# One broadcast compare in place of four for the high one-hots of a graph kernel

## The diff under test

The four compares of a unit with a scalar per partition become one compare of two tensors. The result lies with the four bins interleaved (element, then bin) in place of one bin behind the other, as the low one-hots already do. Both inputs are broadcast: the numbers 0 to 245 repeat four times each, and the four bin values are repeated 246 times. TensorE reads the high one-hots, its moving operand, with a step of four elements. `UB` is 4 and `HB` is 245.

```diff
@@ build, TensorE
                 lo = hot[:, u % 4, 0:P * UB].rearrange("p (w k) -> p w k", k=UB)
-                hi = hot[:, u % 4, P * UB:(P + HB + 1) * UB].rearrange("p (k w) -> p k w", k=UB)
+                hi = hot[:, u % 4, P * UB:(P + HB + 1) * UB].rearrange("p (w k) -> p w k", k=UB)
                 to = psum_unit(u)
                 for k in range(UB):
-                    last = t.matmul(to[:, k, :], lo[:, :, k], hi[:, k, 0:HB], start=True, stop=True)
+                    last = t.matmul(to[:, k, :], lo[:, :, k], hi[:, 0:HB, k], start=True, stop=True)
                 last.then_inc(A["built"], 1)
@@ hot_unit, VectorE
-                for k in range(UB):
-                    o = P * UB + k * (HB + 1)
-                    last = v.tensor_scalar(hot[:, u % 4, o:o + HB + 1], iota_hi[:, :],
-                                           cell_hi[:, bass.ds(b + k, 1)], None, ALU.is_equal)
-                last.then_inc(A["hot"], 1)
+                v.tensor_tensor(out=hot[:, u % 4, P * UB:(P + HB + 1) * UB].rearrange("p (w k) -> p w k", k=UB),
+                                in0=iota_hi[:, :].unsqueeze(2).to_broadcast([P, HB + 1, UB]),
+                                in1=cell_hi[:, bass.ds(b, UB)].unsqueeze(1).to_broadcast([P, HB + 1, UB]),
+                                op=ALU.is_equal).then_inc(A["hot"], 1)
```

## The program it belongs to

```python
# 6250 nodes with 128 features, 106250 edges (src, dst), sorted by dst
h = relu(layernorm(x))
for W_l, W_r, b in two_layers:                 # the two SAGE layers
    agg = segment_sum(h[src], dst) / max(count(dst), 1)
    h = relu(agg @ W_l + h @ W_r + b)
x = x + h
h = relu(layernorm(x))                         # the edge layer
m = segment_sum(relu(concat(h[dst_or_src]) @ W_interact + b_i), src) / 4
x = x + h + relu((h + m) @ W_update + b_u)
```

## Baseline

| what | us |
|---|---|
| median of the runs | 1951.91 |
| the profiled execution | 1950.13 |
| its span | 1948.3 |
| VectorE busy | 1491.7 |
| TensorE matmul busy | 1701.8 |
| the 1024 high compares, L1561 (mean 352 ns) | 281.7 |
| the 1024 build matmuls, L1079 (mean 284 ns) | 161.3 |
| the 256 evictions, L886 (mean 1271 ns) | 321.9 |

### Its profile

The page is one execution under the profiler, slowest core; times in us unless marked ns, Lnnn a source line. Parts: engine busy times, 40 slices in busy tenths (PEclk is TensorE's granted clock), DMA queues, the critical chain, the costliest instruction groups (busy, mean ns, idle before and its releaser), DMA issues.

```text
span 1948.3 us, 45392 instructions
## 1 busy us (share of the span) xinstructions
PE 1701.8 (87%) x16724; PEld 1461.4 (75%) x16724; DVE 1491.7 (77%) x5509; ACT 1038.3 (53%) x2022; POOL 1166.6 (60%) x1152
## 2 busy tenths in 40 slices
PE   1605777999999988999999956999999999999998
PEld 1503544777777765777777655999999999999998
DVE  7959999999999922666763455788877877778776
ACT  1725544766666642000000054878777777777776
POOL 3262999366656302455663017777777777777775
PEclk9956999999999999999999987999999999999999
DMA  3005522546454566566666413343444334444442
GB/s 96 1 1 151 206 87 86 199 140 229 156 208 170 177 268 204 203 249 240 242 237 221 152 47 76 109 119 103 111 115 112 109 103 121 111 107 109 121 108 71
DMA packets 135014, 276.47 MB, mean 142 GB/s; under 512 B 21160, under 2 KB 82393, under 8 KB 134794
## 3 DMA queue, kind: packets, MB, share of 16 engines
q1 hardware_dynamic: 98427, 201.82, 30.0%
q0 software_dynamic: 34784, 71.17, 14.0%
q10 hardware_dynamic: 1584, 0.59, 0.1%
HBM read 192.26 MB, written 84.45 MB: 142 GB/s over the span
## 4 chain that ended last, share of the span: by engine, by line
PE 38%; DVE 29%; POOL 13%; issue 12%; DMA 4%; ACT 2%; DVEq 1%; SPq 1%; POOLq 0%
PE ps L1093 17%; DVE hot L1561 11%; POOL cells L796 7%; PE ps L1247 6%; PE ps L1240 5%; PE ps L1258 4%; DVE hot L1555 4%; POOL cell_lo L796 3%; POOL cell_hi L796 3%; DMA cells<-b_rows,work 2%; PE ps L1126 2%; DVE keys L1623 2%; DVE hrow L1582 1%; DVE keys L1622 1%; DVE share L1689 1%
## 5 line engine op out<-in xcount | busy, mean ns | idle before, releaser
L1093 PE MATMUL ps<-slab,table 128*128 128x320 bf16 x4704 | 688.6, 301 | 2.5 <-DVE table L1770 2.4
L1093 PEld LDWEIGHTS ps<-slab,table 128*128 128x128 bf16 x4704 | 461.0, 98 | 168.1 <-DVE table L1770 2.9
L886 ACT ACTIVATE slab<-ps 128x980 bf16<-128x980 f32 x256 | 321.9, 1271 | 237.9 <-PE ps L1079 237.4
L796 POOL DMA_INDIRECT cells<-b_rows,work x336 | 320.6, 954 | 102.2 <-issue 94.2
L1247 PE MATMUL ps<-slab 125*128 125x128 bf16 x5496 | 356.8, 219 | 0.3
L1247 PEld LDWEIGHTS ps<-slab 125*128 125x128 bf16 x5496 | 333.2, 98 | 4.7 <-DVE slab L1851 0.8
L1240 PE MATMUL ps<-table 125*128 125x128 f32 x1800 | 316.6, 285 | 1.7 <-DVE table L1845 1.7
L987 ACT ACTIVATE lnw<-iota_w,keys 128x125 f32<-128x125 f32 x900 | 289.8, 389 | 1.6 <-POOL slab L787 1.6
L1561 DVE TENSOR_SCALAR hot<-iota_hi,cell_hi 128x246 bf16<-128x246 bf16 x1024 | 281.7, 352 | 0.0
L1240 PEld LDWEIGHTS ps<-table 125*128 125x128 f32 x1800 | 249.3, 192 | 1.9 <-issue 1.9
L756 POOL DMA_INDIRECT hot<-t_rows,pairs x160 | 168.7, 1054 | 126.8 <-PE ps L1126 83.9
(11 more groups left out here) (291 smaller groups left out, 2286.6 us busy)
## 6 DMA issues: line engine op xcount, KB each, us to landing
slabs_d<-slab SPq DMA_DIRECT2D x16, 3920.0 KB, 14.5
slab<-slabs_d SPq DMA_DIRECT2D x16, 3920.0 KB, 13.9
hot<-lane_d SPq DMA_DIRECT2D x50, 576.0 KB
t_rows<-table SPq DMA_DIRECT2D x2, 4800.0 KB, 17.2
cells<-b_rows,work POOLq DMA_INDIRECT x336
inv<-inv_row SPq DMA_DIRECT2D x32, 160.0 KB, 8.4
keys<-up_d SPq DMA_DIRECT2D x50, 96.0 KB
keys<-down_d SPq DMA_DIRECT2D x50, 96.0 KB
```

The lines of the kernel that those rows point to most:

```text
L796: p.indirect_dma_start(rows_g[gi % RS][:, j, :], None, b_rows, bass.IndirectOffsetOnAxis(ap=node_t[:, t:t + 1], axis=0)).then_inc(e_gath[g ...
L886: a.activation(slab[par][:, :, u * UB * BW:(u + 1) * UB * BW].rearrange("p h (k d) -> p k h d", k=UB), psum_unit(u).rearrange("p k (h d) - ...
L1093: last = t.matmul(ps[:, 4 + par, 0:width], table[:, k // TERMS, k % TERMS, :], slab[par][:, k // TERMS, 0:width], start=k == 0, stop=k == ...
```

## On the chip

Slower: a run takes 7.5% more time than it did.

| | before | after |
|---|---|---|
| median, us | 1952.0 (10 runs) | 2102.19 (10 runs, 2083.23 to 2112.06) |
| ratio to before | 1 | 1.0755, 95% interval 1.0715 to 1.0795 |
| profiled execution, us | 1950.13 | 2111.62 |
| its span, us | 1948.3 | 2109.8 |
| last eviction of the first layer starts at, us | 686.95 | 848.64 |

The kernel became 150 us slower, and the whole of it lies in the first layer: in the profiled executions (that of the kernel after is one of its longest) the last eviction starts 161.7 us later in a span that is 161.5 us longer. The first slab took 22.7 us instead of 19.5 (from first eviction to first eviction), slabs 1 to 4 together 175.3 instead of 162.0, and slabs 5 to 15 487.7 instead of 342.0.

A forecast was written before the change was run, and what follows sets the result against it. The prediction took VectorE, busy 49.73 of 50 us late in the first layer, as the bound. Its terms, 5 - 4 + 47 = 48 us over the kernel before, gave 2000 us, with 1972 to 2015 as the range.

The forecast's parts named there:

- The price of the compare: First layer, each unit on VectorE: one unpaired compare of 984 elements takes 1.09 us, 0.31 more than the four.
- The longer compare in the last eleven slabs: First layer, 176 units: the longer compare adds 55 us, about 8 of it in VectorE's waits, so 47 us.
- The sum: Whole change: 5 us for the first slab, minus 4 for slabs 1 to 4, plus 47 for the other eleven: 48 us.
- 8 us of the longer compare vanish in VectorE's waits: Last eleven slabs: of the 55 us added by the longer compare, about 8 fall into VectorE's waits.
- Slabs 1 to 4: First layer: one compare suffers less from GpSimd than four small ones stretched to 1.91 us; at most about 4 us gained.
- the chain of folds is fixed: GpSimd in slabs 1 to 4: busy 46.26 of 50 us with fixed folds, limiting the visible gain to about 4 us.
- The stepped read: TensorE's moving operand: up to 0.4 us a unit, but 0.3 us of slack in each, so it adds little.
- The other side: First layer: the compare is paired, takes 0.58 us, and TensorE bounds the layer at about 1938 us; faster was given 0.09.

## Looking back

### Why the prediction was wrong

The direction was right and the size was off by three: 48 us forecast, 150 measured. The main cause of the outcome is the one two-input compare. It acts twice: it is longer than the four, and it leaves VectorE with nothing but instructions that read two inputs from SBUF for 5 to 15 us at a stretch, during which a gather on GpSimd does not finish. With the compare alone, written so that TensorE needs no stepped read, the kernel took 2094.95 us against 1947.96 (ratio 1.0758), the whole slowdown. With one four-element one-input instruction added to every unit of that kernel it took 2028.17. So at least 67 us are held gathers, with the idle time and the lower clock of TensorE that follow them, and at most 80 us the longer compare: in these 80 are up to 20 us of the added instruction itself (256 times 0.08) and gathers that are still held for up to 3.68 us.

- **The price of the compare** was forecast at 1.09 us where the four take 0.78. It took 1.10. The rate was about 1.04 ns per element for the interleaved form (mean 1234 ns), whose first input stands still for four elements at a time, and for the form by bin (1240 ns), whose second input stands still for a whole bin; in each the other input moves on with every element. The Trainium skill's "Vector Engine (DVE) Microarchitecture Reference", section 5.1, reports 1x, one element per step, for a two-source op whose one input reads a single element over and over. This case agrees, with either input as the one that stands still.
- **The longer compare in the last eleven slabs** was forecast at 47 us. With the compare alone and the small instruction, which leaves no gather over 3.68 us, those slabs took 399.1 us instead of 342.0, 57 more, and about 14 of it is the small instruction (176 times 0.08). That leaves about 43 us: this term was sized well, by subtraction.
- **The missing term, and the step that failed,** is GpSimd. The sum held only VectorE and TensorE for these slabs, let 8 us of the longer compare vanish in VectorE's waits, and took the gathers as unchanged, at nothing. The slabs took 487.7 us, 145.7 more, where 47 were forecast. The gathers did not stay as they were: single ones took up to 14.44 us, where the longest before took 2.35. The tail groups wait for them on TensorE, VectorE waits for the tail groups (89.4 us in 16 waits), and both engines stood still. Adding one small one-input instruction per unit to the changed kernel brought the longest gather to 3.45 us, these slabs to 407.8 us, and the kernel from 1.0755 to 1.0473. The Trainium skill's "SBUF — State Buffer", "Who interferes with whom", says that an instruction of VectorE with two SBUF inputs contends with GpSimd's reads, and infers that it leaves the generation of DMA descriptors alone. The trace agrees with the first: each of the changed kernel's 14 gathers over 5 us was held by instructions with two inputs in SBUF, and six of them were let go when a TENSOR_TENSOR with one input in PSUM came. On the second the measurement decides: gathers issued from GpSimd were held.
- **Slabs 1 to 4** were forecast 4 us faster, since the four small compares were stretched to 1.91 us there. They became 13 us slower, 175.3 us against 162.0. VectorE did gain time, as forecast: its high compares took 90.8 us of these slabs instead of 111.5. But it then waited 25.0 us for GpSimd's folds (L744), and the folds' first step took 2609 ns in the mean instead of 2387, which over its 50 times is 11 us. The step that failed is that the chain of folds is fixed: the two-input compare stretches it, as the mean is 2609 ns with the compare alone too, and 2349 ns with the stepped read alone. In one fold and compare of the changed kernel both were stretched:

```profile
305.89 1.95 DVE L1559 TENSOR_TENSOR hot<-iota_hi,cell_hi 128x984 bf16<-128x984 bf16 x1
...
306.88 3.10 POOL L740 TENSOR_SCALAR keys<-blk 128x832 bf16<-128x832 bf16 x1
```

- **The stepped read** was given up to 0.4 us a unit, a figure for which it named no row, and said to add little, because the longer compare leaves TensorE slack. Four build matmuls took 1.04 us instead of 0.59, 0.45 us more. By itself the step costs 65 us (2013.09 us, TensorE busy 50.00 of 50). On top of the compare it adds 11 us with the small instruction in place (2038.75 against 2028.17) and nothing without it (1.0755 against 1.0758). That it adds little held, though in the changed kernel the slack came from the waits for gathers as well.
- **The other side**, a compare that handles two elements in a step and takes 0.58 us, did not occur.

What stays open is why a gather got through at four boundaries inside such runs, and whether reduces or copies let it go as well.

### What to carry to other kernels

Before you merge small one-input instructions of VectorE into a two-input one, look at what GpSimd runs beside it: the small ones may be the only points at which its gathers get through, and the profile shows it as one DMA_INDIRECT that lasts as long as the unbroken run. Look at where the inputs lie, too: only instructions with both of them in SBUF held the gathers here. Price a two-input bf16 compare with a broadcast operand that stands still at one element per step, 1.04 ns here, no less than the same number of float32 elements. When two engines are both near full, as here at 49.73 and 47.29 of 50 us, price each side of a change alone and together, as the costs do not add.

### What the runs showed of the hardware

- A gather on GpSimd was held for up to 15.10 us by back-to-back TENSOR_TENSOR instructions of VectorE with both inputs in SBUF, of 0.41 and 1.17 us each. Most boundaries between them did not release it; four did, for gathers of 1.4 to 1.7 us. The gather was done 0.81 to 0.84 us after the last of them ended, whether VectorE then fell idle, ran a TENSOR_SCALAR of only four elements (0.08 us of the engine), or ran a TENSOR_TENSOR with one input in PSUM.
- A bf16 moving operand read with a step of four elements (8 bytes) makes four matmuls of 245 columns take 1.04 us instead of 0.59 at a granted clock of 1.00, the level of 2.4 GHz: one starts 0.220 us after the other, instead of 0.109 (medians in the kernels after and before). At a granted clock of 0.50, 1.2 GHz, four take 1.05 us with the step and 0.98 without it. So the stepped read took the same time at both levels. The weights were read with the same step in all kernels, and four loads span 0.46 us in both the kernel before and the one with the compare alone and the small instruction.
- A two-input bf16 compare ran at about 1.04 ns per element (1.10 us for 984, less 0.07) when an input's innermost step was zero, and at about 0.51 when both were contiguous in runs of four (0.33 us for 512, less 0.07).
